# Top-k cross attention of a two-layer decoder: which of four heads is masked on ScalarE and GpSimd

## What was changed

Head 0 went to ScalarE and GpSimd, and heads 1 to 3 to VectorE. Now head 3 goes to ScalarE and GpSimd, and heads 0 to 2 to VectorE. ScalarE makes the mask of a head one quarter step after its exponential, so that of head 3 falls into quarter step 0 of the next step; GpSimd's multiply, which stays at the head of its work for the step, is then that of head 3. The second hunk moves the threshold that the mask uses to another column, and keeps its computation at the first step of each tile.

```diff
         if n >= (NT - 1) * NCH:
             return True
-        return h > 0
+        return h < 3
...
             out = keep[:, k % KEEPS, 0:width]
-            limit = below[:, i % 2, 0:1]
-            if n == NCH * i:
+            limit = below[:, i % 2, h - 2:h - 1]
+            if n == NCH * i + (h == 2):
                 act.wait_ge(least_ready, i + 1)
                 link(act.activation(limit, least[:, i % 2, h:h + 1], ACT.Copy, scale=2.0 ** -24 - 1.0))
             act.wait_ge(e_ready, NH * n + h + 1)
```

## What the kernel has to compute

```python
scores = jnp.einsum('bthd,bghd->bhtg', Q, K) / np.sqrt(DH)
topv, topi = jax.lax.top_k(scores, K_TOP)            # K_TOP = 32
probs = jax.nn.softmax(topv, axis=-1)
attn = jnp.zeros_like(scores).at[bi, hi, ti, topi].set(probs)
attn_mean = attn.mean(axis=1)                        # over the 4 heads
c_t = jnp.einsum('btg,bgd->btd', attn_mean, V)
```

## The kernel as it stood

| what | value |
|---|---|
| median of 3 runs | 1688.83 us (1686.48 to 1690.91) |
| profiled execution | 1688.83 us, span 1686.9 us |
| granted TensorE clock over the span | 0.924 |
| busy, whole span | PE 82%, DVE 75%, ACT 53%, POOL 38% |
| first and last exponential of this stage | 666.3 and 1218.0 us |

### One profiled run, no edit

One profiled execution on the slowest core, in us unless ns is written; L12 is line 12 of the kernel. 1 busy time (PEld: TensorE's weight loads), 2 busy tenths in 40 slices (PEclk: granted clock), 3 DMA queues, 4 the chain that ended last, 5 costly groups with the idle time before them and its releaser, 6 DMA issues. The chain is left out here.

```text
span 1686.9 us, 19857 instructions
## 1 busy us (share of the span) xinstructions
PE 1391.5 (82%) x6727; PEld 734.8 (44%) x6781; DVE 1265.7 (75%) x2873; ACT 894.9 (53%) x1409; POOL 642.3 (38%) x412
## 2 busy tenths in 40 slices
PE   5677799999997757889899898888866549999798
PEld 2222344333334512455455555555645323333465
DVE  4999577855506679999999999998957556766433
ACT  4665211466633312788878778788811245666321
POOL 2665211122102000878788787878800020000012
PEclk9799899999997977999999999999977759999899
DMA  6000111000007620000000000000020200000000
GB/s 150 1 1 0 34 56 42 0 1 1 0 0 164 129 66 1 1 1 1 1 1 1 1 1 1 1 1 1 1 100 18 74 15 1 1 1 1 1 1 13
DMA packets 30967, 37.33 MB, mean 22 GB/s; under 512 B 13983, under 2 KB 24990, under 8 KB 29730
## 3 DMA queue, kind: packets, MB, share of 16 engines
q1 hardware_dynamic: 28302, 23.91, 5.1%
q10 hardware_dynamic: 2552, 12.02, 3.5%
HBM read 29.68 MB, written 6.24 MB: 21 GB/s over the span
## 5 line engine op out<-in xcount | busy, mean ns | idle before, releaser
L1567 PE MATMUL psum<-film_ka,film_context_qa 97*128 97x427 bf16 (+3 forms) x896 | 332.5, 371 | 75.6 <-DVE search_and_weigh_kept L1772 30.6
L1965 ACT ACTIVATE search_and_weigh_e<-psum,search_and_weigh_bias 128x512 f32<-128x512 f32 (+1 forms) x416 | 274.1, 669 | 97.1 <-PE psum L1569 76.2
L1772 DVE MAX8 search_and_weigh_kept<-psum 128x8 f32<-128x213 f32 (+1 forms) x960 | 317.0, 373 | 7.3 <-PE psum L1569 6.7
L1569 PE MATMUL psum<-film_kb,film_context_qb 128*128 128x427 bf16 (+2 forms) x843 | 308.6, 367 | 0.0
L1838 POOL TENSOR_TENSOR search_and_weigh_e<-search_and_weigh_e 128x1024 f32<-128x1024 f32 (+1 forms) x91 | 207.2, 2277 | 79.5 <-DVE search_and_weigh_e L1805 59.0
L1805 DVE SCALAR_TENSOR_TENSOR search_and_weigh_e<-psum,film_context_top,search_and_weigh_e 128x512 f32<-128x512 f32 (+1 forms) x325 | 230.8, 717 | 8.5 <-ACT search_and_weigh_e L1965 6.7
L1567 PEld LDWEIGHTS psum<-film_ka,film_context_qa 97*128 97x128 bf16 x896 | 92.6, 103 | 203.4 <-DVE search_and_weigh_kept L1772 93.8
L1866 PEld LDWEIGHTS psum<-ctx_rows,search_and_weigh_mean_T 128*128 128x128 f32 (+1 forms) x816 | 122.4, 193 | 30.1 <-issue 3.5
L3080 POOL TENSOR_TENSOR residual<-residual,top_expert_kept 128x1024 f32<-128x1024 f32 x7 | 16.4, 2349 | 296.0 <-DVE top_expert_kept L3037 296.0
L1828 POOL TENSOR_TENSOR search_and_weigh_e<-search_and_weigh_e,search_and_weigh_keep 128x512 f32<-128x512 f32 (+1 forms) x91 | 102.2, 1123 | 68.8 <-ACT search_and_weigh_keep L1944 68.4
L2843 DVE TENSOR_REDUCE gqa_attend_low<-psum 128x1 f32<-128x128 f32 (+7 forms) x128 | 94.1, 755 | 43.1 <-PE psum L2762 40.6
(11 more groups left out here) (550 smaller groups left out, 2530.6 us busy)
## 6 DMA issues: line engine op xcount, KB each, us to landing
film_kb<-film_k_rows ACTq DMA_DIRECT2D x4, 1601.0 KB
film_ka<-film_k_rows ACTq DMA_DIRECT2D x3, 1601.0 KB
ctx_T<-in_ctx_T SPq DMA_DIRECT2D x1, 2401.5 KB
gqa_experts_w<-in_L_ffn_W SPq DMA_DIRECT2D x1, 2048.0 KB
film_convolve_back<-in_dft_back SPq DMA_DIRECT2D x1, 1728.0 KB, 12.6
film_k_rows<-cross_attention_film_hi SPq DMA_DIRECT2D x6, 256.0 KB, 2.0
film_k_rows<-cross_attention_film_mid SPq DMA_DIRECT2D x6, 256.0 KB, 2.0
film_k_rows<-cross_attention_film_low SPq DMA_DIRECT2D x6, 256.0 KB, 2.0
```

The costliest lines, as they stand in the source:

```text
L1567: pe.matmul(out, a["qa"][0:ROWS, h, rows], a["ka"][0:ROWS, h, c + b:c + b + cols], start=True, stop=False)
L1569: last = pe.matmul(out, a["qb"][:, h, rows], a["kb"][:, h, c + b:c + b + cols], start=False, stop=True)
L1772: last = dve.max(kept[:, h % 2, PER_PIECE * u + s, :], bank[:, lo:hi])
L1965: act.activation(e[:, n % RING, sub, 0:PIECES[u][1]], ps[:, SEARCH_BANKS + q % WEIGH_BANKS, 0:PIECES[u][1]], ACT.Exp, bias=bias[:, i % 2, ...
```

## Timing with the edit

The edit cost 0.98% of the run time.

The changed kernel takes 1704.88 us (median of 4 runs, 1701.76 to 1706.23), the kernel before 1687.65 us beside it. The ratio is 1.0098, with a 95% interval of 1.0076 to 1.0121: slower by 1.0%, about 16.5 us. The profiled execution has a span of 1699.7 us, against 1686.9 us before, and all of the difference arises in the stage of the change: its first exponential starts at 665.5 us (666.3 before), its last at 1231.7 us (1218.0 before).

What follows compares the result with a forecast made beforehand. The prediction took VectorE as the limit, with its instruction sum unchanged. A gain of 1 us from smoother ScalarE work and a loss of 1 us from the later mean left 1689 us, no measurable change, range 1683 to 1696 us.

Steps and rivals of the forecast that it cites:

- The change neither adds nor removes an instruction, so the sum on VectorE is nought: VectorE, each step: still three masks of 717 ns each; only the head going the second way moves, so 0 us change.
- VectorE is the limit of the stage: Stage of the change: VectorE busy 98.72 of 100 us, TensorE 89.91, GpSimd 84.45, ScalarE 78.73; searches find scores ready.
- The mean comes up to 2.4 us later: End of each step, last head through ScalarE and GpSimd: mean up to 2.4 us later, costing VectorE 1 us in all.
- ScalarE's work lies more evenly and gives 1 us back: ScalarE's quarter steps: Sign and Relu leave the one before exponential and mean copy; gain 7 us at most, 1 us counted.
- The strongest way to the other side: Seven tile changes: late mean stalls TensorE 2.4 us each, half starves VectorE; about 8 us, 1697 us; chance of slower 0.20.

## Looking back

### Why the prediction was wrong

The forecast was 1689 us and no change; measured was 1.0% more. **The main cause is a hold.** At each of seven tile changes VectorE computes a bias and a threshold by three instructions over 128x4 elements in SBUF. Routing head 3 instead of head 0 moved GpSimd's long addition (2.34 us) and its sum (1.27 us) onto them, and two of them then lasted until the GpSimd instruction ended: 1.39 and 1.10 us. From start to end the three went from 1.23 to 2.73 us at most of the changes, 10.0 us more over the seven. With the same heads routed as after the change, but the three instructions written so that they aren't held (single elements, one tensor input each), the kernel took 1689.3 us: 0.79 of the 0.98% was gone, 13.3 us (between 8 and 18 us). That the long durations are waits shows a run of the changed kernel with 1.30 us of further searches ahead of the three at each tile change: the first of the three then took 0.18 us instead of 1.39, they ended as late as without the searches, and a tile took 74.80 us against 74.78.

Point by point:

- *The change neither adds nor removes an instruction, so the sum on VectorE is nought.* This is the step that failed. The count stayed the same, the durations didn't: the three small instructions took 8.6 us before and 18.6 us after. They stood in no row of the sum, as they were 1.7% of VectorE's busy time in the stage (8.6 of 506 us between 700 and 1225 us). Their rows gave a warning: before, they took 0.40 us and 0.61 us for four elements, where a third of the same size took 0.16, with ends that matched GpSimd's to 0.03 us. They were already being held.
- *VectorE is the limit of the stage.* Mostly right: busy 98.7% before and 98.0% after. But about 15 of the 18.6 us of the three small instructions were waiting, and about 5 of their 8.6 us before (an estimate from 0.15 + 0.17 + 0.16 us where nothing holds them). Nor does each microsecond at the tile change count in full: 9.1 us of searches added there, with nothing held, cost 5.2 us (between 1.5 and 9) by the run times, and 0.77 us per tile for 1.30 us of work by the trace.
- *The mean comes up to 2.4 us later.* Right in size: GpSimd's long addition started 3.32 us ahead of the first small instruction before and 0.97 us ahead of it after, 2.35 us later. Wrong in its victim. TensorE didn't wait for the mean at all (3.6 us before in 400 us, none after); the delay did its harm by where it put GpSimd's reading of SBUF. Before, GpSimd had been made to wait for VectorE's mask of the last head, so it was idle just when the last of the small instructions ran.
- *ScalarE's work lies more evenly and gives 1 us back.* Not seen, and probably wrong in sign. With nothing held, VectorE waited 9.1 us for exponentials with head 3 routed and 5.2 us with head 0, and the kernel was 2.5 us slower, which is within the uncertainty. The 2.7 us that the prediction took for VectorE's wait on ScalarE were also only those ahead of the masks; another 3.5 us in the same 400 us stood ahead of the first small instruction, for ScalarE's logarithm.
- *The strongest way to the other side: TensorE stalls 2.4 us at each tile change and starves VectorE.* TensorE did stop at the tile change, 1.82 us, but because VectorE, held, gave back no PSUM bank. Behind the second to the sixth change its granted clock was 0.72 to 0.74 over 6 us, part of them at 1.2 GHz, against 1.00 behind the same changes before, and VectorE then waited 0.53 us for a search, 2.5 us in five tiles. With the same heads routed and nothing held, the stop was 0.27 us, the wait 0.0 us and the clock 1.00.

How the cost divides shows in the length of a tile, from one tile change to the next (one profiled execution of each kernel). From the second change to the sixth it is 72.56 us before, 74.78 us after, and 72.92 us with the same heads routed and nothing held. So the hold costs 1.86 of the 2.22 us per tile. From the first exponential of the stage to the last it is 566.2 us after and 555.1 us with nothing held, 11.1 us, which fits the 13.3 us of the run times within their uncertainty. Behind the first tile change TensorE had stood for 1.82 us too, but its clock stayed at 1.00, and that tile was only 1.06 us longer than with nothing held (73.97 against 72.91 us). About 1.06 us per tile therefore comes with VectorE's own lost time, and about 0.80 us with the lower clock and the late searches behind it.

Left open: why the clock fell behind five of these stops and not behind the first. It fell without such a hold too: before the change it was 0.72 from 878 to 884 us, and the tile that ended there took 72.98 us, where its neighbours took 72.42 us. Routing head 3 with nothing held keeps a cost of 0.36 us per tile, 2.5 us over seven, which the run times don't separate from nothing; its cause wasn't tested.

### What to carry to other kernels

Where VectorE and GpSimd both read SBUF, moving work in time is not neutral: look at which VectorE instructions with two SBUF inputs will run beside which long GpSimd instruction. Look for small VectorE instructions whose duration is several times that of a like one and whose end matches a GpSimd end; that time is a wait, though the profile calls it busy. Write such instructions with one SBUF tensor input and a single element each; both were changed here at once, and one input alone wasn't enough, as a tensor_scalar over four elements was held too. Or put useful work ahead of them: they end when GpSimd does, as long as that work fits into the hold.

### What the runs showed of the hardware

- A 128x4 instruction of VectorE took 0.15 to 0.17 us alone and up to 1.39 us beside a GpSimd addition, with ends 0.01 to 0.03 us apart. A tensor_scalar over 128x4 was held too (0.61 us), while one over 128x1 with a pointer scalar in SBUF (a factor or term that is read from memory, one value for each partition) ran through a 2.34 us addition, four in 0.58 us. The Trainium skill, page "SBUF — State Buffer", section "Who interferes with whom", names tensor_scalar among those that can enter a two-port mode, and says that an instruction with at most one SBUF input outside these modes doesn't contend; both agree.
- The masks of VectorE, with the scores in PSUM and the exponentials in SBUF, took 0.72 to 0.75 us whether GpSimd ran or not.
- Work ahead of a held instruction is free up to the length of the hold: 1.30 us of MAX8 at each tile change moved the length of a tile from 74.78 to 74.80 us. With nothing held, the same work moved it from 72.56 to 73.33 us.
- TensorE's granted clock was 0.74 in a window of 6 us around a stop of 1.82 us, and 1.00 behind a stop of the same length at the first tile change. Four weight loads of the context in the slow stretch took 1.19 us, at 1.2 GHz, against 0.63 us at 2.4 GHz before.
